# GpSimd makes its drives two steps ahead of the scan instead of three

### What does this kernel compute?

```python
xn = _layernorm(x)                       # (32, 512, 256)
# mamba(xn): D_INNER 512, D_STATE 16
xi, z = split(layernorm_gb(xn) @ W_in)
xc = silu(causal_conv(xi) + conv_b)
dt_lo, Bm, Cm = split(xc @ W_xp)
delta = softplus(dt_lo @ W_dt + dt_bias)
def step(h, inp):
    dA = exp(dt_t[..., None] * A)
    h = h * dA + (dt_t * u_t)[..., None] * B_t[:, None, :]
    y = einsum('bdn,bn->bd', h, C_t)
y = (scan(step) + xc * D_skip) * silu(z)
mamba = y @ W_out + xn
# ffn(xn): silu(xn @ wg.T) * (xn @ wu.T) @ wd.T, int weights / 127
out = xn + mamba + ffn
```

### What was edited?

One constant. After `weigh(s)` GpSimd makes the drive of step s + 2, where it made that of s + 3; the drives ahead of the first step are likewise those of 2 steps, not 3. Nothing is computed otherwise, and every wait is for the same event as before.

```diff
 BC_SLOTS = 8
 H_RING = 5
 DECAY_RING = 4
-LEAD = 3
+LEAD = 2
 SKIP_PAIR = 4
```

### What did one profiled run look like?

How to read it: one execution, slowest core, us unless ns; L and a number is a source line. 1 busy time by engine, 2 the same in 40 slices (tenths; PEclk the granted TensorE clock), 3 DMA queues, 4 the chain that set the end, 5 groups by cost and what they waited for, 6 DMA issues and landing times.

```text
span 557.3 us, 6141 instructions; the slowest of 8 cores (553.4 to 557.3 us)
## 1 busy us (share of the span) xinstructions
PE 468.0 (84%) x2136; PEld 328.7 (59%) x2136; DVE 482.0 (86%) x391; ACT 357.3 (64%) x507; POOL 415.1 (74%) x192
## 2 busy tenths in 40 slices
PE   5792764899989699888999999877988989796996
PEld 4261543567455586557555886546545766555875
DVE  3728778999988889989998899999999985999993
ACT  3567259667839926867859935666988834863700
POOL 1003967938679788896689877886899997988980
PEclk9876675788868888888888788899999989987887
DMA  7569500100277600100169600100169401000001
GB/s 208 169 172 325 183 0 1 38 1 16 68 223 228 185 19 20 38 1 1 39 184 269 225 20 19 41 0 1 38 187 300 155 19 57 1 0 1 0 1 38
DMA packets 17742, 48.64 MB, mean 87 GB/s; under 512 B 1776, under 2 KB 11440, under 8 KB 13744
## 3 DMA queue, kind: packets, MB, share of 16 engines
q1 hardware_dynamic: 17712, 48.26, 28.5%
HBM read 41.96 MB, written 6.29 MB: 87 GB/s over the span
## 4 chain that ended last, share of the span: by engine, by line
DVE 34%; PE 28%; issue 11%; ACT 11%; POOL 10%; DMA 4%; SPq 1%; DVEq 0%; ACTq 0%; POOLq 0%
DVE h L941 21%; PE general L502 9%; PE yT L606 7%; PE general L495 6%; POOL h L1010 6%; DVE drive L925 5%; DVE CPRE L857 4%; POOL h L1025 4%; DMA BC<-rows_out 3%; ACT decay L780 3%; ACT L633 2%; ACT decay_p L780 1%; PE general L530 1%; DVE HG L873 1%; PE drive L495 1%
## 5 line engine op out<-in xcount | busy, mean ns | idle before, releaser
L1010 POOL TENSOR_TENSOR h<-h,BC 128x1024 f32<-128x1024 f32 x127 | 297.9, 2362 | 43.7 <-DVE h L941 43.7
L941 DVE TENSOR_TENSOR_SCAN h<-decay,drive 128x1024 f32<-128x1024 f32 x88 | 200.3, 2276 | 3.7 <-ACT decay L780 2.6
L606 PE MATMUL yT<-eye,h 128*128 128x128 f32 x1024 | 156.0, 307 | 33.3 <-POOL h L1010 22.1
L606 PEld LDWEIGHTS yT<-eye,h 128*128 128x128 f32 x1024 | 136.7, 158 | 72.8 <-issue 36.7
L925 DVE TENSOR_TENSOR drive<-du_p,BC 128x1024 f32<-128x1024 f32 x88 | 108.2, 1230 | 17.4 <-DMA BC<-rows_out 9.4
L780 ACT ACTIVATE decay<-DELTA,negA 128x511 f32<-128x511 f32 x176 | 114.9, 710 | 0.1
L941 DVE TENSOR_TENSOR_SCAN h<-decay_p,h 128x1024 f32<-128x1024 f32 x40 | 91.2, 2279 | 7.9 <-POOL h L1025 4.4
L780 ACT ACTIVATE decay_p<-DELTA,negA 128x511 f32<-128x511 f32 x80 | 51.8, 680 | 30.3 <-DVE h L941 30.1
L633 ACT ACT_TABLE_LOAD x52 | 66.7, 1283 | 1.7 <-PEq L1095 0.7
L1025 POOL TENSOR_TENSOR h<-XC,BC 128x1024 f32<-128x1024 f32 x21 | 49.8, 2372 | 15.9 <-PE yT L606 15.9
L495 PE MATMUL general<-XNT,W_u 128*128 128x512 f32 x96 | 53.6, 693 | 4.9 <-DVE HG L873 4.9
(11 more groups left out here) (88 smaller groups left out, 420.6 us busy)
## 6 DMA issues: line engine op xcount, KB each, us to landing
BC<-rows_out SPq DMA_DIRECT2D x31, 1024.0 KB, 6.7
rows_out<-xp_rows SPq DMA_DIRECT2D x4, 512.0 KB, 4.4
XHT<-out SPq DMA_DIRECT2D x4, 512.0 KB, 3.9
out<-XHT SPq DMA_DIRECT2D x8, 256.0 KB, 2.3
CPRE<-x SPq DMA_DIRECT2D x3, 512.0 KB, 8.6
out<-CPRE SPq DMA_DIRECT2D x3, 512.0 KB, 3.5
W_in<-w_in SPq DMA_DIRECT2D x2, 512.0 KB, 9.4
BC<-rows_out SPq DMA_DIRECT2D x2, 512.0 KB, 6.0
```

The source lines that it names most:

```text
L606: last = pe.matmul(yT[:, t * P:(t + 1) * P], h[:, (STEPS * b + s) % H_RING, j, t * P:(t + 1) * P], eye[:, :], is_transpose=True, start=(pa ...
L941: nc.vector.tensor_tensor_scan(h[:, g % H_RING, :, :].rearrange("p a b -> p (a b)"), decayed.rearrange("p a b -> p (a b)"), driven.rearran ...
L1010: nc.gpsimd.tensor_tensor(hs, hs, BC[:, n, 2:4, :], ALU.mult).then_inc(weighted, 1)
```

### How fast was the old version?

| | |
|---|---|
| time before, median of 2 runs | 560.02 us (559.81 to 560.22) |
| the profiled execution's own time | 559.09 us |
| its span, slowest core | 557.3 us |
| DVE busy | 482.0 us (86%) |
| PE busy | 468.0 us (84%) |
| POOL busy | 415.1 us (74%) |
| ACT busy | 357.3 us (64%) |
| scans, L941 | 88 + 40, 2.28 us each |
| VectorE drives, L925 | 88, 1.23 us each |
| GpSimd weighs, L1010 | 127, 2.36 us each |
| GpSimd drives, L1025 | 40, 2.37 us and less each |

### What happened to the run time?

Change in run time: +3.6%.

The change makes the kernel slower by 3.56%: 580.87 us (577.97 to 585.83) beside 560.71 us for the kernel before in the same comparison, a ratio of 1.0356 with a 95% interval of 1.0318 to 1.0394. That is 20 us, where 5 were forecast. A ratio here is taken between fast runs alone (within 1.5% of the kernel's fastest, with both dies alike), while a time beside it is the median of all runs, so the two can differ a little.

A forecast was written before the change was run, and what follows sets the result against it. The prediction took VectorE to set the pace while the steps run. It summed 560.0 + 4.8 (block of four) + 1 (pairs of neighbours) = 565.8, less 0.8 for earlier TensorE sums, to 565 us, range 559 to 573.

The forecast's parts named there:

- VectorE sets the pace in the steps: While the steps run, VectorE scans and makes drives nearly without a gap, waiting only 4.4 us for a GpSimd drive.
- GpSimd's waits for a slot of h mostly go: GpSimd waited 30.4 us in 16 waits for a slot of h; with an older slot most of those waits go.
- VectorE did not wait for these, so little of them is worth anything: VectorE did not wait for the weighs and TensorE sums that come earlier, so little of the 30.4 us is gained.
- Single steps and pairs of neighbours: 1 us in all: Drives ready after 4.7 us, wanted after 3.5 to 4.7, just fit; neighbouring pairs in the first three rows lose 1 us.
- The block of four loses 4.8 us: Last row, tile 1, steps 104 to 107, all GpSimd's: drives come behind DU and weigh, scan of 107 4.8 us later.
- Nothing behind the block gives it back: After step 107 the 4.8 us loss stays, as VectorE is full.
- Earlier sums give 0.8 us: Weighs and TensorE's sums come earlier, which takes 0.8 us off the forecast time.

### Why was the prediction wrong?

The kernel became 3.56% slower (580.87 us; the 560.71 us of the kernel before beside it), outside the range of 559 to 573 us. The main cause is two costs on VectorE, which sets the pace, of about 10 us each. One is that VectorE waits for GpSimd's drives, 21.1 us instead of 4.4. The other is that the same 12 normalisations (XN, four in each of the rows 1 to 3) take 13.0 us instead of 4.1, because GpSimd's instructions now run at the moments when they are due, and hold them up. VectorE's other waits shrank by 5.3 us, so that its busy time (10.2 us more) and its idle time (11.4 us more) make up the 21.6 us by which the span grew. Beside a time of 584.24 us for the change, making 13 of the 40 drives three steps ahead again gave 573.79 us; putting statistics, which GpSimd doesn't hold up, in the place of 12 normalisations gave 573.03 us; and with both done, in another comparison, the kernel took 562.60 us where the change took 581.28 and the kernel before 560.79.

The steps of the prediction, one by one:

- *VectorE sets the pace in the steps.* Right. Its scans slip by 23.0 us from the first to the last, and the span grew by 21.6 us.
- *GpSimd's waits for a slot of h mostly go.* Right: 30.4 us became 2.0. *VectorE did not wait for these, so little of them is worth anything.* This step failed, by what it left out: three of them were the gaps in which VectorE's normalisations ran at full speed. Ahead of steps 11, 43 and 75 GpSimd stood 3.54, 2.07 and 1.50 us waiting for TensorE while four normalisations took 1.38 us each time; after the change it had weighs and drives running there, and they took 5.01, 4.49 and 3.51 us. This term, +8.9 us of XN, was missing from the sum altogether. The four groups of still smaller instructions beside it (`shifts`, `sum_scale`, two of `norm_in`, all of 128x4 values) came to +0.9 us together, since `shifts` rose by 4.3 us and the others fell. One wait was worth something the other way: the drive that waited 3.09 us for its slot had GpSimd's `rstd` behind it, a value for the normalisation for which VectorE waited 3.43 us ahead of step 7, and that wait is gone.
- *Single steps and pairs of neighbours: 1 us in all.* This is the other step that failed. Of the 21.1 us of waits for drives, 9.0 were in the block of steps 104 to 107, and 12.2 at nine other steps: 3.39 at step 4, 1.25 at 10, 1.79 at 32, 0.86 at 41, 1.28 at 46, 0.56 at 63, 1.27 at 64, 0.90 at 99, 0.88 at 118. At steps 4, 32 and 64 there were 1.01, 1.58 and 1.79 us of waiting before as well (the profile names no releaser for the last two), so the change added 12.2 - 4.4 = 7.8 us of waiting, not 1. The prediction's own sum had drives ready 4.7 us after the scan two steps back and wanted after 3.5 to 4.7 us. It called that fitting, though the drive is in time only where VectorE wants it after the full 4.7 us, and then with nothing to spare.
- *The block of four loses 4.8 us.* Right in the two traces: the scan of step 103 was 15.6 us late, that of 107 21.5, which is 5.9 us over the block where 4.8 were forecast, and the scan of 105 waited 4.93 us behind the DU product. That the block alone is worth this in time wasn't shown: with only its four drives early again the kernel took 582.04 us, in a comparison without the change beside it.
- *Nothing behind the block gives it back.* Right: 21.5 us at step 107 and 23.0 at step 127.
- *Earlier sums give 0.8 us.* Near in size. VectorE's waits for TensorE fell from 21.8 us to 20.6, some shorter and some longer (2.31 us ahead of step 93, 0.69 before), and the wait for `rstd` above came on top.

How a VectorE instruction is held up stands in the traces. In the kernel after, two `shifts` run from 74.25 us for 2.39 us, and GpSimd's drive beside them from 74.27 for 2.35, both ending within 0.02 us, where such an instruction takes 0.15 us otherwise:

```profile
74.25 2.39 DVE L832 SCALAR_TENSOR_TENSOR shifts<-moments,rstd 128x4 f32<-128x4 f32 x2
74.27 2.35 POOL L1025 TENSOR_TENSOR h<-XC,BC 128x1024 f32<-128x1024 f32 x1
```

The trace of the kernel before held the same sign, so that it could have been read there: a `sum_scale` of 128x4 values took as long as the weigh beside it.

```profile
75.83 2.34 POOL L1010 TENSOR_TENSOR h<-h,BC 128x1024 f32<-128x1024 f32 x1
75.90 2.29 DVE L830 TENSOR_SCALAR sum_scale<-rstd 128x4 f32<-128x4 f32 x1 [3.43 <-POOL rstd L983]
```

VectorE's own drives (1.23 us) and scans (2.28 us) have the same length before and after, though they run beside GpSimd's instructions all the time. One thing that differs is where the operands lie: `drive`, `du_p` and `decay_p` are tensors in PSUM, where this kernel's matrix products go too, so a drive or a scan reads only one tensor from SBUF, where its other tensors lie, while `shifts` reads two small tensors from SBUF and XN goes from SBUF to SBUF. That alone doesn't decide it, since the statistics go from SBUF to SBUF too and aren't held up, and no run here moved an operand.

The Trainium skill, "SBUF — State Buffer", section "SBUF: two separate sides", states that VectorE and GpSimd share a pair of ports which is an exclusive lock for a whole instruction, and that VectorE needs it in a 2-port mode, or with two inputs in SBUF while GpSimd's instruction reads SBUF. By that rule `shifts` is held up and the drives and scans are not, and XN is if it runs in a 2-port mode; the traces agree: 408 ns or up to 2,425 ns for XN, 151 ns or up to 2,322 ns for `shifts`, and no change for drives and scans. The Trainium skill, "VectorE: DVE Perf Modes", section "What auto-detection actually checks", gives a single source and a destination in SBUF as a condition of the 2-port mode, which XN meets. That XN ran in this mode no run shows: its 0.41 us is also the time of the statistics over the same 256 values.

Left open: the kernel before took 560 to 561 us in two comparisons and 573 to 574 us in two others, on other chips, and the change 581 to 584 us in the three that held it. So the change costs 20 us on one chip and 10.4 on another. Where the kernel before is slow, it isn't so on all cores: in one execution of 573.62 us its cores took from 556.7 to 571.8 us, and the one at 571.8 had the higher granted clock of the two (0.864 and 0.841), so the clock doesn't explain it. Over all executions of that comparison the median core went from 566.3 us to 580.3 with the change, 14 us. No trace of the kernel before was taken where it is slow. It would fit that its normalisations meet GpSimd there too, since nothing in its order keeps the gaps where they are, and since the statistics made even the kernel three steps ahead 3.2 us shorter there (569.94 beside 573.14, with a ratio whose interval of 0.9933 to 1.0006 still holds 1), but that was not measured. Nor is it shown how much of the normalisations' delay is brought on by late drives: with the 13 drives three steps ahead again XN took 8.7 us in one trace and 11.7 in another, between the 4.1 of before and the 13.0 of after.

### What carries over to other kernels?

An engine's idle time can be worth something to its neighbour: before you write off the waits of an engine that isn't the bottleneck, look at what the pacing engine runs in exactly those gaps, and whether that instruction can run beside it. A lead that leaves a producer ready just as the consumer wants it is not a fit but a tie: count its loss at every step where it occurs, from the durations of both chains. And look in the trace for short VectorE instructions that sometimes last as long as GpSimd's instruction beside them (here the normalisations, `shifts`, `sum_scale` and `norm_in`, not the statistics): the profile's busy time counts the delay as work (VectorE's rose from 482.0 us to 492.2). Put them where GpSimd stands, by order and not by luck.

### What did the runs show of the hardware?

- A VectorE instruction of 128x4 elements that takes 0.15 us can last 2.32 us, until GpSimd's instruction beside it ends; four normalisations of 128x256 took 1.38 us in a gap of GpSimd and 3.51, 4.49 and 5.01 us beside its instructions.
- BATCH_NORM_STATS of the same 128x256 tiles in SBUF took 0.40 to 0.43 us in every trace, beside GpSimd or not. Drives and scans with one input in PSUM kept their times too (1.23 and 2.28 us).
- The same kernel took 560.8 us on one chip and 573.8 on another, 13.0 us more; the changed kernel took 581.3 and 584.2 there, 3.0 us more.
